# Ratio attention: each 128-column product issued as four products of 32 columns, with q in two fixed slots

## The chip, the cores and the metric

The kernel runs on one core of a Trainium2 chip. The metric is the time of one execution in device microseconds (us). The core has five engines that run side by side and meet at semaphores: TensorE (PE; its weight loads are listed apart, as PEld), VectorE (DVE), ScalarE (ACT), GpSimd (POOL) and SyncE (SP), which here issues the DMAs.

## The reference

The network is one attention layer with 16 heads of 16 dimensions over 4096 positions, followed by two layers of windowed attention and a gated MLP. Only the first attention is touched by the change. Its weights are a ratio of two products instead of a softmax:

```python
q = jax.nn.elu(q) + 1
k = jax.nn.elu(k) + 1
rot_q = apply_rope(q)
rot_k = apply_rope(k)
attn_num = jnp.einsum('bhid,bhjd->bhij', rot_q, rot_k)
attn_denom = jnp.einsum('bhid,bhjd->bhij', q, k)
attn_weights = attn_num / attn_denom
out = jnp.einsum('bhij,bhjd->bhid', attn_weights, v)
```

## The kernel before

The first stage projects x to q, k and v, splits every value of q and k (plain and rotated) into three bf16 parts and stores them as `qk_part0` to `qk_part2` in device memory. `ratio_attention` is the second stage and the longest. Per head it takes six pairs of parts (`QPART`, `KPART`), stacked over 96 partitions, so that one bf16 product with 96 rows gives a nearly exact fp32 result.

The work is cut into **bodies**: 16 heads times 8 chunks of 512 query columns, 128 bodies. A body goes through 32 **tiles** of 128 keys; two tiles are a **unit** (16 per body) and four are a **quad** (8 per body).

- PE makes, for each tile, a denominator (line 690, `ps_d`, from `qf` and `kf`) and a numerator (line 696, `ps_n`, from `qr` and `kr`). Both are bf16 products with 96 rows, 128 columns of weights and 512 columns of data.
- ACT takes the inverse square root of a unit's denominators (line 758), into a ring `y` of 8 units. The square of that is taken by POOL for 11 of the 16 units (line 672: units 0, 2, 3, 5, 6, 8, 9, 11, 12, 14, 15) and by ACT for the five others (line 766).
- DVE multiplies the numerator with it (line 794, `wt`, a ring of 8 tiles).
- PE multiplies `wt` with the values of the head pair (line 703, `values`, `ps_o`). These are fp32 products with 128 rows and only 32 columns of weights: the four tiles of a quad stand side by side in the four groups of 32 columns and write four groups of 32 partitions. An fp32 product is recorded as two weight loads and two passes.
- After a body DVE copies `ps_o` to `osb` (line 782, ahead of tile 5 of the next body), and SP stores it.

The order on PE is written out by hand and is the same in each of the 8 quads of a body: numerator, two denominators, two numerators, two denominators, numerator, and then the values of the quad before. The denominators run three units ahead of the numerators (`AHEAD`). A numerator waits until DVE is through with the tile three before it (`NRING` = 3 banks). In quad 1 the values also wait for DVE's copy.

SP loads the whole next head (24 DMAs of 128 KB, lines 627 to 631) into the other half of `qf`, `kf`, `qr` and `kr` once a head has begun, and then makes the eight stores of the head. PE reads q and k at addresses that it works out at run time from the loop's counter.

Of the kernel before, what the change touches and what calls it, by code (L numbers as in the profile page):

```python
# [9 lines left out]
BF16 = mybir.dt.bfloat16  # L10
ds = bass.ds

P = 128
# [563 lines left out]
def ratio_attention(nc, a, v_all, parts, groups_out):  # L577
# [3 lines left out]
    with ExitStack() as t:  # L581
# [6 lines left out]
        qf = sb("qf", [KROWS, 2 * N], BF16)  # L588
        kf = sb("kf", [KROWS, 2 * N], BF16)
        qr = sb("qr", [KROWS, 2 * N], BF16)  # L590
        kr = sb("kr", [KROWS, 2 * N], BF16)
# [7 lines left out]
        head_loaded = sem("head_loaded")  # L599
# [8 lines left out]
        LOADS = 4 * len(QPART)  # L608
# [16 lines left out]
        @block.sync  # L625
        def _(sp):
            def load_head(row, at):
                for (dst, f, qk, order) in ((qf, 0, 0, QPART), (kf, 0, 1, KPART), (qr, 1, 0, QPART), (kr, 1, 1, KPART)):
# [4 lines left out]
            def store(m, row, par, col):  # L633

                sp.wait_ge(out_copied, m + 2)
# [4 lines left out]
            def head(h, par, load_next):  # L640
                row, nxt = sp.snap(h * E), sp.snap(h * E + E)
                if load_next:

                    sp.wait_ge(num_done, h * (NC * TILES) + 1)
                    sp.wait_ge(head_loaded, h * (16 * LOADS) + 16 * LOADS)
                    load_head(nxt, (1 - par) * N)
                else:

                    sp.wait_ge(head_loaded, 16 * LOADS * H)
                    sp.sem_inc(head_loaded, 16 * LOADS)  # L650
                with sp.Fori(0, NC) as ic:
                    store(h * NC + ic, row, par, sp.snap(ic * CH))

            load_head(0, 0)
            with sp.Fori(0, H // 2 - 1) as h2:
                for par in range(2):
                    head(h2 * 2 + par, par, True)
            with sp.Fori(H // 2 - 1, H // 2) as h2:
                for par in range(2):
                    head(h2 * 2 + par, par, par == 0)  # L660
            sp.wait_ge(out_stored, 16 * GROUPS * BODIES + STORED0)
# [25 lines left out]
        def _(pe):  # L687
            def den(k_at, q_at, u):
                for j in (0, 1):
                    mm = nc.tensor.matmul(ps_d[:, u % 2, j, :], kf[:, ds(k_at + (2 * u + j) * P, P)], qf[:, ds(q_at, CH)],  # L690
                                          start=True, stop=True)
                mm.then_inc(den_done, 1)

            def numerator(n, k_at, q_at, tile):
                pe.wait_ge(w_ready, n * TILES + (bank_before(tile) + 1 + W0))
                nc.tensor.matmul(ps_n[:, tile % NRING, :],  # L696
                                 kr[:, ds(k_at + tile * P, P)], qr[:, ds(q_at, CH)],
                                 start=True, stop=True).then_inc(num_done, 1)
# [6 lines left out]

            pe.wait_ge(cleared, 2)
            pe.wait_ge(head_loaded, 16 * LOADS)

# [6 lines left out]
            with pe.Fori(0, BODIES) as n:  # L715
                at = n % (2 * NC)
                nxt = (n + 1) % (2 * NC)
                q_at, k_at = at * CH, (at // NC) * N
                q_nx, k_nx = nxt * CH, (nxt // NC) * N

                def ahead(u):
                    if u == UNITS:

                        pe.wait_ge(head_loaded, ((n + 1) // NC) * (16 * LOADS) + 16 * LOADS)

                    pe.wait_ge(rsqrt_done, n * UNITS + (u - 1 + RS0))
                    if u < UNITS:
                        den(k_at, q_at, u)
                    else:
                        den(k_nx, q_nx, u - UNITS)  # L730

                for quad in range(QUADS):
                    tile, u = GROUPS * quad, 2 * quad + AHEAD
                    numerator(n, k_at, q_at, tile)
                    ahead(u)
                    numerator(n, k_at, q_at, tile + 1)
                    numerator(n, k_at, q_at, tile + 2)
                    ahead(u + 1)
                    numerator(n, k_at, q_at, tile + 3)

                    pe.wait_ge(w_ready, n * TILES + (tile + W0))
                    if quad == 1:
                        pe.wait_ge(v_staged, n // PAIR + 1)
                        pe.wait_ge(out_copied, n + 1)
                    values((quad - 1) % QUADS)
# [1017 lines left out]
```

## Time and profile before

| | us |
|---|---|
| median of 3 runs | 5034.0 (5031.27 to 5038.87) |
| profiled execution, its own time | 5030.69 |
| span of its trace | 5028.9 |
| bodies of ratio attention, first to last copy of `osb` | 278.9 to 3195.5 |

The page of the profile gives busy times over the whole span: PE 94%, DVE 75%, ACT 69%, POOL 63%. These are averages over stages with different limits. The page's 40 slices show that POOL is busy over 90% up to about 3190 us and little after that, which is where ratio attention ends. The timeline of one engine gives start, length and number of instructions, and in square brackets how long the engine was idle before and what ended that. Matmuls are recorded with their latency and overlap; how fast PE goes is read from start to start.

### The profile page before, as it was taken

The numbers are of one execution on the slowest core, as the hardware profiler recorded it, in microseconds if no ns is written. First come the engines' busy times: TensorE is split into PE (matmuls) and PEld (weight loads), VectorE is DVE, ScalarE is ACT, GpSimd is POOL, SyncE is SP. The second block draws the span as 40 slices with busy tenths as digits, with TensorE's granted clock in tenths as the row PEclk, the third lists the DMA queues.
The fourth block names the chain that finished last, engine by engine and source line by source line (L and its number), as shares of the span: only waits on it lengthen the run. The fifth ranks groups of instructions, "written<-read, shape, count | busy, mean of one in ns | idle before, by whom it ended". The sixth has DMA issues, their size and how long they took to land. (4 is left out here: it accounts for less than half of the span.)

```text
span 5028.9 us, 103187 instructions
## 1 busy us (share of the span) xinstructions
PE 4738.2 (94%) x24954; PEld 1990.0 (40%) x24954; DVE 3796.7 (75%) x5638; ACT 3475.0 (69%) x4607; POOL 3173.3 (63%) x2078
## 2 busy tenths in 40 slices
PE   7689999999999999999999999679999898999899
PEld 4323333333333333333333333237677345777544
DVE  7778888888888888888888888656766235676433
ACT  5578888888888888888888888435555223555432
POOL 5779999999999999999999999422221102222110
PEclk9889999999999999999999999889999999999999
DMA  4532022022012102202202200320000000000000
GB/s 143 158 43 30 6 30 31 5 31 30 13 24 31 24 12 30 31 5 31 30 6 30 31 5 6 106 74 4 4 4 2 17 0 25 4 4 4 1 13 21
DMA packets 104103, 138.73 MB, mean 28 GB/s; under 512 B 41432, under 2 KB 77440, under 8 KB 97920
## 3 DMA queue, kind: packets, MB, share of 16 engines
q1 hardware_dynamic: 104064, 138.26, 13.5%
q8 instruction: 18, 0.29, 0.0%
q14 instruction: 21, 0.17, 0.0%
HBM read 92.05 MB, written 46.14 MB: 27 GB/s over the span
## 5 line engine op out<-in xcount | busy, mean ns | idle before, releaser
L672 POOL TENSOR_TENSOR y<-y 128x1024 f32<-128x1024 f32 x1408 | 2653.1, 1895 | 286.2 <-ACT y L758 262.1
L794 DVE TENSOR_TENSOR wt<-ps_n,y 128x512 f32<-128x512 f32 x4096 | 2541.9, 682 | 353.7 <-PE ps_n L696 311.6
L758 ACT ACTIVATE y<-ps_d 128x1024 f32<-128x1024 f32 x2048 | 2014.1, 1021 | 377.5 <-PE ps_d L690 372.2
L696 PE MATMUL ps_n<-qr,kr 96*128 x4096 | 1397.1, 382 | 0.0
L690 PE MATMUL ps_d<-qf,kf 96*128 (+1 forms) x4102 | 1224.5, 380 | 0.4 <-ACT y L758 0.4
L703 PE MATMUL ps_o<-wt,v_pair 128*32 128x512 f32 x8200 | 1092.5, 605 | 5.6 <-POOL v_pair L679 2.2
L696 PEld LDWEIGHTS ps_n<-qr,kr 96*128 x4096 | 395.5, 97 | 1295.7 <-issue 1045.9
L766 ACT ACTIVATE y<-y 128x1024 f32<-128x1024 f32 x640 | 673.2, 1052 | 0.0
L690 PEld LDWEIGHTS ps_d<-qf,kf 96*128 (+1 forms) x4102 | 399.8, 98 | 377.7 <-issue 50.2
L1280 ACT ACTIVATE wa_pr<-wa_sm,wa_mn 128x256 f32<-128x256 f32 x512 | 254.2, 498 | 324.3 <-DVE wa_mn L1363 324.3
L1107 POOL TENSOR_TENSOR wa_u<-wa_u,wa_vs 128x256 f32<-128x256 f32 x64 | 46.6, 729 | 660.8 <-DVE wa_vs L1331 660.8
L1150 PE MATMUL wa_ps_p<-w_qkv_l,wa_hst 128*128 128x512 f32 x768 | 370.1, 619 | 15.0 <-POOL wa_hst L1093 15.0
L1652 DVE SCALAR_TENSOR_TENSOR mlp_hm<-mlp_ps_a,b,mlp_ge 128x512 f32<-128x512 f32 x96 | 71.9, 749 | 322.8 <-PE mlp_ps_a L1535 314.8
L703 PEld LDWEIGHTS ps_o<-wt,v_pair 128*32 128x32 f32 x8200 | 161.4, 108 | 368.6 <-issue 263.3
L1613 ACT ACTIVATE mlp_ge<-mlp_ps_g,b 128x512 f32<-128x512 f32 x96 | 65.9, 687 | 338.0 <-PE mlp_ps_g L1535 338.0
L1488 POOL TENSOR_TENSOR mlp_sqsum<-mlp_sq 128x512 f32<-128x512 f32 x16 | 20.3, 1268 | 372.8 <-ACT mlp_sq L1590 372.8
L1191 PEld LDWEIGHTS wa_ps_ov<-wa_vv,wa_pT 128*128 128x128 f32 x2048 | 243.3, 192 | 30.8 <-issue 30.8
L1191 PE MATMUL wa_ps_ov<-wa_vv,wa_pT 128*128 (+1 forms) x2048 | 242.8, 272 | 1.1 <-issue 1.1
L1150 PEld LDWEIGHTS wa_ps_p<-w_qkv_l,wa_hst 128*128 128x128 f32 x768 | 138.1, 193 | 185.6 <-issue 185.6
L1535 PE MATMUL mlp_ps_g<-mlp_hn,w 128*128 128x512 f32 (+1 forms) x384 | 186.2, 608 | 7.5 <-DVE mlp_hn L1643 7.5
L1287 ACT ACTIVATE wa_pT<-wa_ps_t 128x1024 f32<-128x1024 f32 x128 | 131.1, 1025 | 87.1 <-PE wa_ps_t L1177 87.1
L1358 DVE TENSOR_TENSOR wa_sm<-wa_ps_sc,wa_masks 128x1024 f32<-128x1024 f32 x128 | 156.1, 1219 | 44.4 <-PE wa_ps_sc L1168 44.4
(155 smaller groups left out, 4063.5 us busy)
## 6 DMA issues: line engine op xcount, KB each, us to landing
qk_part<-p SPq DMA_DIRECT2D x48, 512.0 KB, 3.3
value_groups<-osb SPq DMA_DIRECT2D x512, 32.0 KB, 1.6
og<-value_groups SPq DMA_DIRECT2D x32, 512.0 KB, 7.4
qf<-qk_part SPq DMA_DIRECT2D x96, 128.0 KB, 4.4
kf<-qk_part SPq DMA_DIRECT2D x96, 128.0 KB, 7.7
qr<-qk_part SPq DMA_DIRECT2D x96, 128.0 KB, 10.9
kr<-qk_part SPq DMA_DIRECT2D x96, 128.0 KB, 14.2
xn<-in_L_attn_x SPq DMA_DIRECT2D x8, 512.0 KB, 4.7
```

Source lines behind the costliest of these rows:

```text
L672: nc.gpsimd.tensor_tensor(y[:, r], y[:, r], y[:, r], ALU.mult).then_inc(sq_pool, 1)
L690: mm = nc.tensor.matmul(ps_d[:, u % 2, j, :], kf[:, ds(k_at + (2 * u + j) * P, P)], qf[:, ds(q_at, CH)], start=True, stop=True)
L696: nc.tensor.matmul(ps_n[:, tile % NRING, :], kr[:, ds(k_at + tile * P, P)], qr[:, ds(q_at, CH)], start=True, stop=True).then_inc(num_done, 1)
L703: nc.tensor.matmul(ps_o[32 * g:32 * g + 32, :], v_pair[:, tile, :], wt[:, tile % WRING, :], start=(quad == 0), stop=(quad == QUADS - 1)).t ...
L758: nc.scalar.activation(y[:, u % YRING], ps_d[:, u % 2], ACT.Abs_reciprocal_sqrt).then_inc(rsqrt_done, 1)
L766: nc.scalar.activation(y[:, q % YRING], y[:, q % YRING], ACT.Square).then_inc(sq_act, 1)
L794: nc.vector.tensor_tensor(wt[:, tile % WRING, :], ps_n[:, tile % NRING, :], y[:, u % YRING, tile % 2, :], ALU.mult).then_inc(w_ready, 1)
L1150: mm = nc.tensor.matmul(ps_p[:, n, :], hst[:, par, k, :], w[:, k, n * INNER:(n + 1) * INNER], start=(k == 0), stop=(k == DH - 1))
L1191: mm = nc.tensor.matmul(ps_o[:, h // 2, (h % 2) * FD:(h % 2 + 1) * FD], pT[:, g, r * 2 + xx, slot, :], vv[:, ds(at[slot] + h * FD, FD)], s ...
L1280: nc.scalar.activation(pr[:, g, hh, :], sm[:, g, hh, :], ACT.Exp, bias=mn[:, g, hh:hh + 1], scale=-1.0, accum_out=den[:, par, h:h + 1]).th ...
L1358: nc.vector.tensor_tensor(sm[:, g].rearrange("p (r x) n -> p r x n", r=2), ps_s[:].rearrange("p r (x n) -> p r x n", x=2), bcast(bcast(mas ...
L1535: return nc.tensor.matmul((ps_g if n else ps_a)[at:at + size, x % 2, :], w1[:, k, n * HID + lo:n * HID + lo + size], hn[:, par, k, :], sta ...
```

## The change

Every denominator and every numerator becomes four products with 32 columns of weights each, one per column group, which write the four groups of 32 partitions of the same bank (`by_columns`); all four read the same 512 columns of data. The semaphore goes up with the last of the four. `values` is as it was.

q is no longer held for whole heads but in two slots of one chunk each, k in two halves as before. SP therefore loads q chunk by chunk (12 DMAs of 16 KB per body, once the body that used the slot has made its last numerator) and k head by head (12 DMAs of 128 KB). PE's loop is written out over head parity and slot, so that all addresses are constants: a loop of two bodies that runs three times per head, then two more bodies, for each of two heads.

```diff
@@ -585,10 +585,10 @@
-        qf = sb("qf", [KROWS, 2 * N], BF16)
-        kf = sb("kf", [KROWS, 2 * N], BF16)
-        qr = sb("qr", [KROWS, 2 * N], BF16)
-        kr = sb("kr", [KROWS, 2 * N], BF16)
+        qf = sb("qf", [KROWS, 2, CH], BF16)
+        kf = sb("kf", [KROWS, 2, N], BF16)
+        qr = sb("qr", [KROWS, 2, CH], BF16)
+        kr = sb("kr", [KROWS, 2, N], BF16)
...
-        head_loaded = sem("head_loaded")
+        k_loaded = sem("k_loaded")
+        q_loaded = [sem("q_loaded0"), sem("q_loaded1")]
...
-        LOADS = 4 * len(QPART)
+        LOADS = 16 * 2 * len(QPART)
+        COLS = P // GROUPS
...
+            def load(dst, order, qk, row, col, n, done):
+                for f in range(2):
                     for g, part in enumerate(order):
                         rows = parts[part][2 * (2 * f + qk):2 * (2 * f + qk) + 2].rearrange("m p n -> (m p) n")
-                        sp.dma_start(dst[g * E:(g + 1) * E, ds(at, N)], rows[ds(row, E), :]).then_inc(head_loaded, 16)
+                        sp.dma_start(dst[f][g * E:(g + 1) * E, :], rows[ds(row, E), ds(col, n)]).then_inc(done, 16)
+
+            def load_k(h, par):
+                load((kf[:, par], kr[:, par]), KPART, 1, sp.snap(h * E), 0, N, k_loaded)
+
+            def load_q(h, col, slot):
+                load((qf[:, slot], qr[:, slot]), QPART, 0, h, col, CH, q_loaded[slot])
+
+            def store(n, row, par, col):
...
+            def next_q(n, slot, row, col):
+                sp.wait_ge(num_done, n * TILES + TILES)
+                sp.wait_ge(q_loaded[slot], (n // 2) * LOADS + LOADS)
+                load_q(row, col, slot)
...
+            def head(h, par, more):
+                row = sp.snap(h * E)
+                if more:
                     sp.wait_ge(num_done, h * (NC * TILES) + 1)
-                    sp.wait_ge(head_loaded, h * (16 * LOADS) + 16 * LOADS)
-                    load_head(nxt, (1 - par) * N)
-                else:
-
...
+                with sp.Fori(0, NC // 2 - 1) as i:
+                    for slot in range(2):
+                        n = sp.snap(h * NC + i * 2 + slot)
+                        next_q(n, slot, row, sp.snap(i * (2 * CH) + (2 + slot) * CH))
+                        store(n, row, par, sp.snap(i * (2 * CH) + slot * CH))
...
+                    if more:
+                        next_q(n, slot, sp.snap(h * E + E), slot * CH)
...
+                    store(n, row, par, (NC - 2 + slot) * CH)
+
+            load_q(0, 0, 0)
+            load_k(0, 0)
+            load_q(0, CH, 1)
...
-            def den(k_at, q_at, u):
+            def by_columns(out, stationary, at, moving):
+                for g in range(GROUPS):
+                    mm = nc.tensor.matmul(out[COLS * g:COLS * (g + 1)], stationary[:, at + COLS * g:at + COLS * (g + 1)], moving,
+                                          start=True, stop=True)
+                return mm
+
+            def den(par, slot, u):
                 for j in (0, 1):
-                    mm = nc.tensor.matmul(ps_d[:, u % 2, j, :], kf[:, ds(k_at + (2 * u + j) * P, P)], qf[:, ds(q_at, CH)],
-                                          start=True, stop=True)
+                    mm = by_columns(ps_d[:, u % 2, j, :], kf[:, par], (2 * u + j) * P, qf[:, slot])
                 mm.then_inc(den_done, 1)
 
-            def numerator(n, k_at, q_at, tile):
-                pe.wait_ge(w_ready, n * TILES + (bank_before(tile) + 1 + W0))
-                nc.tensor.matmul(ps_n[:, tile % NRING, :],
-                                 kr[:, ds(k_at + tile * P, P)], qr[:, ds(q_at, CH)],
-                                 start=True, stop=True).then_inc(num_done, 1)
+            def numerator(nt, par, slot, tile):
+                pe.wait_ge(w_ready, nt + (bank_before(tile) + 1 + W0))
+                by_columns(ps_n[:, tile % NRING, :], kr[:, par], tile * P, qr[:, slot]).then_inc(num_done, 1)
...
+            def body(h, i2, par, slot, last):
+
+                n = pe.snap(h * NC + i2 * 2 + slot)
+                nt = pe.snap(n * TILES)
+                nu = pe.snap(n * UNITS)
+                par_nx, slot_nx = (1 - par if last else par), 1 - slot
+
+                def ahead(u):
+                    if u == UNITS:
+                        pe.wait_ge(q_loaded[slot_nx], ((n + 1) // 2) * LOADS + LOADS)
+                        if last:
+                            pe.wait_ge(k_loaded, (h + 1) * LOADS + LOADS)
+                    pe.wait_ge(rsqrt_done, nu + (u - 1 + RS0))
+                    if u < UNITS:
+                        den(par, slot, u)
+                    else:
+                        den(par_nx, slot_nx, u - UNITS)
...
-            pe.wait_ge(head_loaded, 16 * LOADS)
+            pe.wait_ge(q_loaded[0], LOADS)
+            pe.wait_ge(k_loaded, LOADS)
...
-            with pe.Fori(0, BODIES) as n:
-                at = n % (2 * NC)
-                nxt = (n + 1) % (2 * NC)
-                q_at, k_at = at * CH, (at // NC) * N
-                q_nx, k_nx = nxt * CH, (nxt // NC) * N
...
+            with pe.Fori(0, H // 2) as h2:
+                for par in range(2):
+                    h = pe.snap(h2 * 2 + par)
+                    with pe.Fori(0, NC // 2 - 1) as i2:
+                        for slot in range(2):
+                            body(h, i2, par, slot, False)
+                    for slot in range(2):
+                        body(h, NC // 2 - 1, par, slot, slot == 1)
             pe.wait_ge(w_ready, BODIES * TILES + W0)
             values(QUADS - 1)
```

PE's order at the seam of two quads of a body (`ps_n` numerators, `ps_o` values, `ps_d` denominators; ISA and REGISTER_ALU are work on registers), before:

```order
L696 MATMUL ps_n<-qr,kr 128x512
L703 MATMUL ps_o<-wt,v_pair 32x512 x4
L695 REGISTER_ALU
L696 REGISTER_ALU
L696 MATMUL ps_n<-qr,kr 128x512
L726 REGISTER_ALU
L690 ISA
L690 MATMUL ps_d<-qf,kf 128x512
L690 ISA
L690 MATMUL ps_d<-qf,kf 128x512
```

and the same place now:

```order
L714 MATMUL ps_n<-qr,kr 32x512 x4
L730 MATMUL ps_o<-wt,v_pair 32x512 x4
L724 REGISTER_ALU
L714 MATMUL ps_n<-qr,kr 32x512 x4
L745 REGISTER_ALU
L714 MATMUL ps_d<-qf,kf 32x512 x8
```

The sequence of products is the same; each of 128 columns is four of 32, and the register work for addresses is gone.

SP's order at the start of a head, where the next operands are loaded, before:

```order
L645 ISA
L631 ISA
L631 DMA qf<-qk_part 16x4096 x6
L631 ISA
L631 DMA kf<-qk_part 16x4096 x6
L631 ISA
L631 DMA qr<-qk_part 16x4096 x6
L631 ISA
L631 DMA kr<-qk_part 16x4096 x6
L651 UNCONDITIONAL_BRANCH
L651 ISA
L638 ISA
```

and now:

```order
L656 ISA
L633 ISA
L633 DMA kf<-qk_part 16x4096 x6
L633 ISA
L633 DMA kr<-qk_part 16x4096 x6
L658 UNCONDITIONAL_BRANCH
L658 ISA
L649 ISA
L633 ISA
L633 DMA qf<-qk_part 16x512 x6
L633 ISA
L633 DMA qr<-qk_part 16x512 x6
```

Only k is loaded ahead of the loop over the head's bodies; the loads of q have moved into that loop, ahead of each body's four stores.

## Rows read from the trace of the kernel before

**Rows 1.** The page: busy times by engine; a queue of instruction loads (count, MB).

```profile
PE 4738.2 (94%) x24954; PEld 1990.0 (40%) x24954; DVE 3796.7 (75%) x5638; ACT 3475.0 (69%) x4607; POOL 3173.3 (63%) x2078
q8 instruction: 18, 0.29, 0.0%
```

**Rows 2.** Busy us (instructions) in a stretch: PE, PEld, DVE, ACT, POOL; clock, DMA share, GB/s.

```profile
1800.00:2200.00 400.00, 399.23 (x2248) 121.20 (x2245) 357.28 (x580) 351.89 (x369) 364.55 (x195) 1.00 0.15 22
```

**Rows 3.** PE's timeline over one quad: start us, length us, instructions.

```profile
1516.49 0.38 PE L696 MATMUL ps_n<-qr,kr 96*128 x1
1516.80 1.06 PE L703 MATMUL ps_o<-wt,v_pair 128*32 128x512 f32 x8
1517.80 0.39 PE L696 MATMUL ps_n<-qr,kr 96*128 x1
1518.02 0.59 PE L690 MATMUL ps_d<-qf,kf 96*128 x2
1518.45 0.59 PE L696 MATMUL ps_n<-qr,kr 96*128 x2
...
1519.32 0.38 PE L696 MATMUL ps_n<-qr,kr 96*128 x1
```

**Rows 4.** The same values by pass, their weight loads, and the values after DVE's copy.

```profile
1516.80 0.64 PE L703 MATMUL ps_o<-wt,v_pair 128*32 128x512 f32 x4
1517.25 0.61 PE L703 MATMUL ps_o<-wt,v_pair 128*32 128x512 f32 x4
1516.80 0.16 PEld L703 LDWEIGHTS ps_o<-wt,v_pair 128*32 128x32 f32 x8 [0.36 <-issue]
...
1511.14 1.06 PE L703 MATMUL ps_o<-wt,v_pair 128*32 128x512 f32 x8
```

**Rows 5.** PE's timeline in window attention: fp32 throughout, 64-row and 128-row products.

```profile
3506.45 0.60 PE L1168 MATMUL wa_ps_sc<-wa_kT,wa_qT 64*128 64x256 f32 x4
...
3506.67 0.38 PE L1168 MATMUL wa_ps_sc<-wa_kT,wa_qT 64*128 64x256 f32 x2
3506.98 0.70 PE L1150 MATMUL wa_ps_p<-w_qkv_l,wa_hst 128*128 128x512 f32 x1
...
3510.09 0.59 PE L1150 MATMUL wa_ps_p<-w_qkv_l,wa_hst 128*128 128x512 f32 x1
3510.52 0.22 PE L1191 MATMUL wa_ps_ov<-wa_vv,wa_pT 128*128 x1
```

**Rows 6.** DVE's timeline, from one copy of osb to the next.

```profile
1510.40 0.68 DVE L782 COPY osb<-ps_o 128x512 f32<-128x512 f32 x1
...
1518.38 2.48 DVE L794 TENSOR_TENSOR wt<-ps_n,y 128x512 f32<-128x512 f32 x4 [0.34 <-PE ps_n L696]
...
1529.75 2.48 DVE L794 TENSOR_TENSOR wt<-ps_n,y 128x512 f32<-128x512 f32 x4 [0.35 <-PE ps_n L696]
1532.58 0.69 DVE L794 TENSOR_TENSOR wt<-ps_n,y 128x512 f32<-128x512 f32 x1 [0.35 <-PE ps_n L696]
1533.19 0.68 DVE L782 COPY osb<-ps_o 128x512 f32<-128x512 f32 x1
```

**Rows 7.** POOL's timeline over the same body.

```profile
1511.25 7.65 POOL L672 TENSOR_TENSOR y<-y 128x1024 f32<-128x1024 f32 x4 [0.93 <-ACT y L758]
1519.84 13.26 POOL L672 TENSOR_TENSOR y<-y 128x1024 f32<-128x1024 f32 x7 [0.94 <-ACT y L758]
```

**Rows 8.** A group of instructions by line: count, busy us, mean ns, idle before.

```profile
L703 PEld LDWEIGHTS ps_o<-wt,v_pair 128*32 128x32 f32 x8200 | 161.4, 108 | 368.6 <-issue 263.3 <-DVE osb L782 60.1 <-DVE wt L794 45.2
```

**Rows 9.** SP's last first-head loads, PE's first wait, a store's size and landing us.

```profile
248.97 2.74 SPq L631 DMA_DIRECT2D kr<-qk_part  x6
...
267.76 1.93 PE L710 MATMUL ps_o<-wt,v_pair 128*32 128x512 f32 x8 [39.34 <-DMA kr<-qk_part]
...
value_groups<-osb SPq DMA_DIRECT2D x512, 32.0 KB, 1.6
```

**Rows 10.** POOL's copy of the values, once per two heads (min/median/max ns).

```profile
L679 POOL COPY v_pair<-v_all x8: 1037/1039/1040, 278.1 to 2832.9; 128x1024 f32 x8
```

More of the change, by code:

```diff
@@ L626, in _ @@
         def _(sp):
-            def load_head(row, at):
-                for (dst, f, qk, order) in ((qf, 0, 0, QPART), (kf, 0, 1, KPART), (qr, 1, 0, QPART), (kr, 1, 1, KPART)):
+            def load(dst, order, qk, row, col, n, done):
+                for f in range(2):
                     for g, part in enumerate(order):
                         rows = parts[part][2 * (2 * f + qk):2 * (2 * f + qk) + 2].rearrange("m p n -> (m p) n")
-                        sp.dma_start(dst[g * E:(g + 1) * E, ds(at, N)], rows[ds(row, E), :]).then_inc(head_loaded, 16)
-            def store(m, row, par, col):
-                sp.wait_ge(out_copied, m + 2)
+                        sp.dma_start(dst[f][g * E:(g + 1) * E, :], rows[ds(row, E), ds(col, n)]).then_inc(done, 16)
[4 more added lines that the diff above has]
+            def store(n, row, par, col):
+                sp.wait_ge(out_copied, n + 2)
                 for g in range(GROUPS):
@@ L638, in store @@
                     sp.dma_start(groups_out[g, ds(row, E), ds(col, CH)], osb[at:at + E, :]).then_inc(out_stored, 16)
-            def head(h, par, load_next):
-                row, nxt = sp.snap(h * E), sp.snap(h * E + E)
-                if load_next:
-                    sp.wait_ge(num_done, h * (NC * TILES) + 1)
-                    sp.wait_ge(head_loaded, h * (16 * LOADS) + 16 * LOADS)
-                    load_head(nxt, (1 - par) * N)
-                else:
[L649 to L652, printed above, removed]
@@ L704, in values @@
                                      start=(quad == 0), stop=(quad == QUADS - 1)).then_inc(av_done, 1)
+            def body(h, i2, par, slot, last):
[13 more added lines that the diff above has]
+                        den(par_nx, slot_nx, u - UNITS)
+                for quad in range(QUADS):
+                    tile, u = GROUPS * quad, 2 * quad + AHEAD
+                    numerator(nt, par, slot, tile)
+                    ahead(u)
+                    numerator(nt, par, slot, tile + 1)
+                    numerator(nt, par, slot, tile + 2)
+                    ahead(u + 1)
+                    numerator(nt, par, slot, tile + 3)
+                    pe.wait_ge(w_ready, nt + (tile + W0))
+                    if quad == 1:
+                        pe.wait_ge(v_staged, n // PAIR + 1)
+                        pe.wait_ge(out_copied, n + 1)
+                    values((quad - 1) % QUADS)
             pe.wait_ge(cleared, 2)
-            pe.wait_ge(head_loaded, 16 * LOADS)
+            pe.wait_ge(q_loaded[0], LOADS)
+            pe.wait_ge(k_loaded, LOADS)
             for g in range(GROUPS):
@@ L714, in _ @@
                 den(0, 0, u)
-            with pe.Fori(0, BODIES) as n:
-                at = n % (2 * NC)
-                nxt = (n + 1) % (2 * NC)
-                q_at, k_at = at * CH, (at // NC) * N
-                q_nx, k_nx = nxt * CH, (nxt // NC) * N
[L721 to L745, printed above, removed]
+            with pe.Fori(0, H // 2) as h2:
[4 more added lines that the diff above has]
+                            body(h, i2, par, slot, False)
+                    for slot in range(2):
+                        body(h, NC // 2 - 1, par, slot, slot == 1)
             pe.wait_ge(w_ready, BODIES * TILES + W0)
```

14 lines of the change are left out of this document (11 added, 3 removed).

## The prediction, made before the changed kernel was run

> **What bounds the kernel now.** I read the page first, then the busy times by stretch, then PE's timeline start to start, and only then the timelines of the engines behind it. PE is busy 94% of the span, but that is an average [rows 1]. Inside ratio attention PE is busy 399.2 us of 400, POOL 364.6, DVE 357.3, ACT 351.9, at the full granted clock, 2.4 GHz [rows 2]. So PE sets the pace there, and the next engine is only 9% behind: whatever PE saves beyond that goes into other waits. One body lasts 1533.19 - 1510.40 = 22.79 us [rows 6], and 128 of them make up 58% of the execution.
>
> The reader is to see in PE's timeline what a quad is made of. Two denominators in a row take 1518.45 - 1518.02 = 0.43 us, so a 128-column product costs 0.216. But from the last numerator to the values it is 0.31 (1516.49 to 1516.80), 0.09 more than a product needs; and from the values to the next numerator 1.00 (1516.80 to 1517.80), although two fp32 passes of 0.43 are 0.86 [rows 3]. The first pass takes 0.45 and not 0.43 (1516.80 to 1517.25), because the four weight loads ahead of it are not hidden [rows 4], and the first numerator after the values shows 0.01 of the same (1517.80 to 1518.02 is 0.22) [rows 3].
>
> What are the 0.09? In window attention all is fp32, and there the same gap stands where 64-row products give way to 128-row ones: 0.22 from pair to pair of the 64-row products (3506.45 to 3506.67), then 0.31 to the first 128-row product; between two different 128-row products it is 0.43 (3510.09 to 3510.52), one pass and no more [rows 5]. So the gap goes with the shape of the array's tiles, not with the data type or with the change of operands. A quad has two such seams.
>
> **The change, part by part.**
>
> *The seams.* After the change all products of the stage use tiles of 32 columns, so neither seam has a change of shape. A quad is now 2.83 us (1516.49 to 1519.32 [rows 3]). Without the seams it is eight products and two passes: 8 x 0.216 + 2 x 0.43 = 2.585. That takes 0.245 us off PE's work in a quad, 1.96 in a body.
>
> *Four products for one.* This holds only if four 32-column products run side by side in the time of one. The trace has no bf16 product of 32 columns. The nearest rows are the values: four of them lie within 0.64 us, where one after another at 0.43 would take over 1.7; the next pass of all four comes 0.45 later, and their eight weight loads lie in 0.16 us though one takes 0.108 [rows 4, 8]. A full 128-column fp32 pass takes 0.43 [rows 5], so four narrow ones overlap almost wholly. The second four weight loads are issued while the first pass is running (they lie within 0.16 us of a pass of 0.45), so loads ahead of a running product in the same columns do happen. Bounds for a product: 0.216 with full overlap; 0.216 + 0.108 = 0.32 if a load of 0.108 [rows 8] comes on top; 0.43 if a bf16 stream in this form is no faster than the fp32 pass. I take 0.216, as the fp32 rows overlap to within 0.02 of a pass.
>
> By the Trainium skill ("TensorE: Matmul & The Clock Gate", Measured speedup vs the span model) four tiles packed by rows gave 3.07 times, not 4. That would make a product 0.216 x 4 / 3.07 = 0.28, an estimate, a quad 3.1 and the sum some 5300. The values of this trace speak against it: 4 x 0.43 in 0.45 is a factor of 3.8 with the load exposed and 4 without.
>
> *What is late next.* I follow one body from the first start of the denominators of unit 11 (PE, 1518.02 [rows 3]). POOL begins to square that unit 1.82 later (1519.84), and then does seven squares without a pause, 13.26 / 7 = 1.894 each [rows 7]. The fifth is unit 0 of the next body, so it ends at 1.82 + 5 x 1.894 = 11.29. DVE uses it at 1529.75 - 1518.02 = 11.73 [rows 6]: 0.44 to spare. Four quads shorter by 0.245 bring that use forward to 10.75, so DVE now waits. A semaphore takes 0.06 (the copy ends at 1510.40 + 0.68 = 1511.08, the values that wait for it start at 1511.14 [rows 4, 6]); the square is late by 11.29 + 0.06 - 10.75 = 0.60. PE has some slack: its numerator of tile 3 needs the product of tile 0 to have ended, and in the quad shown that ends at 1518.38 + 0.69 + 0.06 = 1519.13, 0.19 ahead of the numerator at 1519.32 [rows 3, 6]. So PE loses 0.60 - 0.19 = 0.41, and that numerator starts at 10.75 + 0.94 + 0.41 = 12.10. From 11.35 on DVE works without a pause, 0.60 a product ((2.48 - 0.69) / 3 [rows 6]). Its copy is sixth: it starts at 14.35 and ends at 15.03, while PE, after one product, the values and eight products, would start the values of quad 1 at 12.10 + 9 x 0.216 + 0.86 = 14.90 and has to wait until 15.09: 0.19. The numerator of tile 10 in quad 2 needs DVE's product of tile 7, and loses another 0.08 by the same count. Before, a body had 22.79 - 8 x 2.83 = 0.15 of such losses, 0.05 of it an estimate for the loop's end. New body: 8 x 2.585 + 0.05 + 0.41 + 0.19 + 0.08 = 21.41. POOL does not stop it there: from unit 5 to unit 9 it needs 4 x 1.9 = 7.6, and three quads give 7.75. So a body gains 22.79 - 21.41 = 1.38, of the 1.96 that PE saves.
> Bounds: POOL alone needs 11 x 1.894 = 20.8 a body, a gain of 1.96; and nothing if the seams stay. 127 bodies: 175 us, between 0 and 249.
>
> *POOL's copy of the values* (1.04 us, eight times [rows 10]) no longer finds a pause of 0.93 but one of about 0.4: +0.6 x 8 = 5 us at most; I take 3.
>
> *The start.* PE's first product waits for the 24th load (267.76 [rows 9]). Now it needs 12 small and 12 large ones. Issues are 2.74 / 6 = 0.46 us apart, so 24 of them began at 248.97 + 2.74 - 24 x 0.46 = 240.7 and had landed 27 us later: 1.1 us per large load. Now 5.5 us of small issues and 12 x 1.1 = 13 of large loads, with some 3 for the first to land, make 21.5: -6, between -9 and 0.
>
> *SP's loads in the loop.* Each body now issues 12 loads ahead of its four stores: 12 x 0.46 = 5.5 us, and a load half as large as a 32 KB store should land as fast, in 1.6 us [rows 9]: 7 us. q is asked for at the end of a body and needed in quad 6 of the next (where the denominators of the body after begin), six quads and a half or 17 us later. The stores queue behind them on SP, and DVE needs them a body later. Nothing; if that cover of 10 us were gone, PE would wait in quad 6 of each body.
>
> *PE's loop.* The loop of two bodies has some 1,400 instructions where the old one had 375. The page shows 0.29 MB of instruction loads in all [rows 1], so no loop of before was loaded again. Whether the long one is, no row tells. It jumps back 2 x 16 + 7 = 39 times. Bounds: nothing, or a 32 KB landing of 1.6 us each [rows 9], 62 us; I take 15, nearer to nothing, since no jump of before costs anything visible.
> The Trainium skill ("Runtime: NRT & Kernel Launch", Instruction fetch mechanics) holds a taken branch outside the loaded pages for a stall, and gives PE room for 2,048 instructions. The inner loop would fit, the outer would not. No run here shows it.
>
> Sum: 5030.7 - 175 + 3 - 6 + 15 = 4868 on the profiled execution, which is 3.3 below the median of the runs: **4871**.
>
> **The rivals.**
> 1. *The products do not overlap fully* (slower). Place: every product on PE. If the weight loads are exposed, a product is 0.32, a quad 8 x 0.32 + 0.86 = 3.42 and a body 27.4: 5031 + 4.6 x 127 = 5615. At the rate of the fp32 pass (0.43) a quad is 4.3 and the time near 6500. It decides from 0.247 us a product on, where a quad is 2.83 again. For it: four times as many loads and products, and one stream read four times at full rate, which no row shows. Against: the values, which overlap almost wholly [rows 4]. 0.15 in all: 0.08 for exposed loads, 0.04 for the slow stream, 0.03 for a loss between 0.247 and 0.32 (the side on which the Trainium skill's factor above lies).
> 2. *The seams stay* (it does not do what it says): the drain belongs to the step between bf16 and fp32 after all. Rows 5 speak against it. Then only the start changes: 5028 to 5045. 0.06.
> 3. *Half the gain goes* into jumps (the full 62 us) or into one seam that stays (8 x 0.12 a body, 120 us of 175): 4920 to 5000, about 4950. 0.15.
> 4. *The chain from POOL is looser* than I reckon and a body comes down to 20.8 to 21.1: 4800 to 4830. 0.07.
>
> **How the numbers follow.** My forecast, 4830 to 4920, has 0.57. Faster by over 0.2% (10 us, about what a measurement of this kernel can tell from no change): 0.57 + 0.15 + 0.07 = 0.79; within: 0.06; slower: 0.15. The range reaches from rival 4 to the seams that stay, 4795 to 5040, and leaves out little but rival 1.
>
> **What would show it.** In the trace of the changed kernel: a quad of some 2.6 us, with 0.22 from numerator to values and 0.86 to 0.88 from values to numerator; the four starts of a product within 0.03; PE below 99% busy in the stage, waiting for DVE, and DVE for POOL at tile 0; body 21.4; first product near 261. Wrong would be: products further apart than 0.22 (rival 1), 0.31 and 1.00 as before (rival 2), gaps of a microsecond or more on PE once in two bodies with more than 1 MB of instruction loads (rival 3).

## The result, and the profile after

The changed kernel takes **4882.66 us** (median of 4 runs, 4877.3 to 4888.16); the kernel before, beside it, 5032.64 (5030.94 to 5038.87). The ratio is 0.97, 95% interval 0.9688 to 0.9712. The profiled execution took 4879.12, its trace spans 4877.3 us.

The page, to be held against [rows 1]:

```profile
PE 4565.6 (94%) x49548; PEld 2192.2 (45%) x49548; DVE 3791.8 (78%) x5638; ACT 3444.5 (71%) x4607; POOL 3152.6 (65%) x2078
q8 instruction: 207, 3.39, 0.3%
```

Busy times in the window 1800 to 2200 and in its first 190 us, with the columns of [rows 2]:

```profile
1800.00:2200.00 400.00, 394.38 (x5916) 157.11 (x5912) 375.17 (x610) 365.83 (x388) 381.14 (x205) 1.00 0.16 28
1800.00:1990.00 190.00, 189.23 (x2852) 74.59 (x2848) 180.99 (x295) 176.27 (x187) 183.00 (x99) 1.00 0.14 25
```

Twice as many products, and PE is busy for 173 us less. In the first window it falls from 399.2 to 394.4 of 400 while the three engines behind it rise by 14 to 18 us. Most of that idle time, 3.9 us, is one jump of PE's loop (shown below). In the second window, which has no such jump, PE is still busy for 99.6%: a product is recorded for 0.39 us though the next follows after 0.22, so that a wait of up to 0.2 us is hardly seen in the busy time. It is seen from start to start. The instruction queue loads 3.39 MB where it loaded 0.29.

PE's timeline over one quad, as in [rows 3]:

```profile
1800.56 0.39 PE L714 MATMUL ps_n<-qr,kr 96*32 96x512 bf16 x4
1800.78 0.60 PE L714 MATMUL ps_d<-qf,kf 96*32 96x512 bf16 x8
1801.21 0.60 PE L714 MATMUL ps_n<-qr,kr 96*32 96x512 bf16 x8
1801.64 0.60 PE L714 MATMUL ps_d<-qf,kf 96*32 96x512 bf16 x8
1802.07 0.39 PE L714 MATMUL ps_n<-qr,kr 96*32 96x512 bf16 x4
1802.29 1.03 PE L730 MATMUL ps_o<-wt,v_pair 128*32 128x512 f32 x8
1803.15 0.39 PE L714 MATMUL ps_n<-qr,kr 96*32 96x512 bf16 x4
```

Four products of 32 columns take the 0.22 us that one of 128 took (1800.56 to 1800.78). From the numerator to the values it is 0.22 and no longer 0.31; from the values to the numerator 0.86 and no longer 1.00. The quad is 1803.15 - 1800.56 = 2.59, where it was 2.83.

DVE's timeline from copy to copy, as in [rows 6]:

```profile
1806.60 3.12 DVE L832 TENSOR_TENSOR wt<-ps_n,y 128x512 f32<-128x512 f32 x5 [0.36 <-POOL y L696]
1809.64 0.68 DVE L820 COPY osb<-ps_o 128x512 f32<-128x512 f32 x1
1810.23 11.93 DVE L832 TENSOR_TENSOR wt<-ps_n,y 128x512 f32<-128x512 f32 x19
1822.50 5.07 DVE L832 TENSOR_TENSOR wt<-ps_n,y 128x512 f32<-128x512 f32 x8 [0.34 <-PE ps_n L714]
1827.94 3.12 DVE L832 TENSOR_TENSOR wt<-ps_n,y 128x512 f32<-128x512 f32 x5 [0.36 <-POOL y L696]
1830.98 0.68 DVE L820 COPY osb<-ps_o 128x512 f32<-128x512 f32 x1
```

A body is 1830.98 - 1809.64 = 21.34 us; it was 22.79. Eight quads of 2.59 would be 20.72, so 0.62 a body is lost. PE's weight loads show where (loads that waited for another engine):

```profile
1807.34 0.10 PEld L714 LDWEIGHTS ps_n<-qr,kr 96*32 96x32 bf16 x4 [0.41 <-DVE wt L832]
...
1810.37 0.16 PEld L730 LDWEIGHTS ps_o<-wt,v_pair 128*32 128x32 f32 x8 [0.49 <-DVE osb L820]
...
1820.38 0.12 PEld L714 LDWEIGHTS ps_d<-qf,kf 96*32 96x32 bf16 x8 [0.54 <-ACT y L796]
```

The idle in brackets also holds the time in which products still run; what counts is how far the next product starts behind its place in an undisturbed quad. That is 0.09 at tile 3's numerator (1807.34), 0.21 at the values behind the copy (1810.37), and **0.22 at the denominators of unit 14** (1820.38). The rest is 0.06 at tile 10's numerator and a few hundredths of exposed loads. The third wait was not in the prediction. ACT's and POOL's timelines explain it, and the first:

```profile
1817.44 1.03 ACT L796 ACTIVATE y<-ps_d 128x1024 f32<-128x1024 f32 x1 [0.51 <-PE ps_d L714]
1818.36 1.05 ACT L804 ACTIVATE y<-y 128x1024 f32<-128x1024 f32 x1
1819.31 2.91 ACT L796 ACTIVATE y<-ps_d 128x1024 f32<-128x1024 f32 x3
1822.11 1.05 ACT L804 ACTIVATE y<-y 128x1024 f32<-128x1024 f32 x1
1823.06 1.93 ACT L796 ACTIVATE y<-ps_d 128x1024 f32<-128x1024 f32 x2
```

```profile
1818.55 13.06 POOL L696 TENSOR_TENSOR y<-y 128x1024 f32<-128x1024 f32 x7 [0.56 <-ACT y L796]
```

ACT takes the root of unit 11 (1817.44), squares unit 10 (1818.36), and only then takes the root of unit 12 (1819.31 to 1820.33), which frees the bank for unit 14's denominators. POOL squares units 11, 12, 14, 15, 0, 2 and 3 in a row, 13.06 / 7 = 1.866 each; unit 0, the fifth, ends at 1818.55 + 5 x 1.866 = 1827.88 and DVE starts on it at 1827.94.

Last, the outermost jump of PE's loop. The first row is PE's timeline behind one of them:

```profile
2001.89 0.40 PE L714 MATMUL ps_n<-qr,kr 96*32 96x512 bf16 x4 [3.90 <-issue]
```

The instructions of two lines, the branches of the outer (L776) and of the inner loop (L779), with their count, min/median/max in ns, and first and last start:

```profile
L776 PEldq COMPARE_BRANCH  x8: 78/3889/4828, 611.0 to 3039.9; - x8
...
L779 PEldq COMPARE_BRANCH  x48: 76/215/262, 312.2 to 2997.2; - x48
```

The outer loop jumps back seven times (its eighth branch falls through), and each jump takes 3.8 to 4.8 us, 29.5 together. The inner loop's branches take 0.2, and the steps they stand in are no longer than others.

PE does not always come back at full speed. Behind five of the seven jumps, after PE has stood still for some 4 us, the granted clock falls from 2.4 to 1.2 GHz for a stretch of 3.4 to 6.8 us; nowhere else in the stage does it fall. This is the stretch behind the jump above, with the columns of [rows 2]:

```profile
2003.20:2006.40 3.20, 3.20 (x26) 1.34 (x22) 1.88 (x3) 1.69 (x2) 1.89 (x1) 0.50 0.11 27
```

The two steps without the low clock are longer than their branch alone makes them by 0.3 us, the five with it by 1.0 to 2.0: some 6 us in all, an estimate from these differences.

From first to last copy, span against span:

| term, us | forecast | measured |
|---|---|---|
| 127 bodies (22.79 to 21.41, or to 21.34) | -175 | -184 |
| POOL's copy of the values, jumps, other uneven steps | +3 +15 | +37 |
| start (first copy 278.9 to 274.2) | -6 | -5 |
| the last body and what follows the stage | 0 | 0 |
| sum | -163 | -152 |

The 37 is the time by which steps between copies exceed the common one, 38.8, less 1.9 that the kernel before had (0.28 in each of the seven steps in which POOL copies the values). Of the 38.8, 37.6 lie in the seven steps with a jump. The steps in which POOL copies follow right behind these, and six of the seven are no longer than the common one.

### The profile page after: what moved, and what is told of

It reads as the page before. It is cut to its first block and busy times, and to the rows that moved or that the text cites. A ratio compares the mean times of both kernels' runs of the same rounds, so it can differ in the third digit from the quotient of the medians.

```text
span 4877.3 us, 146762 instructions
## 1 busy us (share of the span) xinstructions
PE 4565.6 (94%) x49548; PEld 2192.2 (45%) x49548; DVE 3791.8 (78%) x5638; ACT 3444.5 (71%) x4607; POOL 3152.6 (65%) x2078
## 3 DMA queue, kind: packets, MB, share of 16 engines
q8 instruction: 207, 3.39, 0.3%
## 5 line engine op out<-in xcount | busy, mean ns | idle before, releaser
L714 PE MATMUL ps_n<-qr,kr 96*32 96x512 bf16 x16384 | 1435.4, 381 | 24.1 <-issue 23.9
L714 PE MATMUL ps_d<-qf,kf 96*32 96x512 bf16 x16408 | 1250.3, 380 | 6.7 <-ACT y L796 0.4
L730 PE MATMUL ps_o<-wt,v_pair 128*32 128x512 f32 x8200 | 1071.2, 596 | 6.5 <-DVE osb L820 0.8
L714 PEld LDWEIGHTS ps_n<-qr,kr 96*32 96x32 bf16 x16384 | 431.1, 94 | 871.5 <-DVE wt L832 607.3
L714 PEld LDWEIGHTS ps_d<-qf,kf 96*32 96x32 bf16 x16408 | 427.1, 96 | 621.5 <-issue 276.2
L730 PEld LDWEIGHTS ps_o<-wt,v_pair 128*32 128x32 f32 x8200 | 241.1, 111 | 202.2 <-DVE osb L820 63.0
```

What stands on the lines that cost most here:

```text
L714: mm = nc.tensor.matmul(out[COLS * g:COLS * (g + 1)], stationary[:, at + COLS * g:at + COLS * (g + 1)], moving, start=True, stop=True)
L730: nc.tensor.matmul(ps_o[32 * g:32 * g + 32, :], v_pair[:, tile, :], wt[:, tile % WRING, :], start=(quad == 0), stop=(quad == QUADS - 1)).t ...
```

## Experiments

A ratio to the kernel before is given where a kernel was run more than once. "Excess" is what uneven steps add over a common body.

### Whole products, everything else as changed

```diff
             def by_columns(out, stationary, at, moving):
-                for g in range(GROUPS):
-                    mm = nc.tensor.matmul(out[COLS * g:COLS * (g + 1)], stationary[:, at + COLS * g:at + COLS * (g + 1)], moving,
-                                          start=True, stop=True)
-                return mm
+                return nc.tensor.matmul(out, stationary[:, at:at + P], moving, start=True, stop=True)
```

> The changed kernel with its products whole again (128 columns), all else as changed: q in slots, loads in the loop, PE's loop written out. Seams: a quad is back at 2.83 us with 0.31 and 1.00 around the values, a body at 22.8; the earlier start stays (5 us), and seven jumps back of the outer loop may cost up to 4 us each where they hide behind nothing: 5020 to 5060. Rival, that the gain came from the slots, from constant addresses or from the smaller loads: near 4880.

Measured: 5045.94 us beside 5034.73, ratio 1.0023 (1.0013 to 1.0032), as expected. A body is 22.73, the excess 30. So the loops, the addresses and the loads of q alone make the kernel 0.2% slower; the whole gain is in the split. PE's timeline has both seams back, 0.31 and 0.99:

```profile
1801.63 0.38 PE L713 MATMUL ps_n<-qr,kr 96*128 96x512 bf16 x1
1801.94 1.06 PE L727 MATMUL ps_o<-wt,v_pair 128*32 128x512 f32 x8
1802.93 0.39 PE L713 MATMUL ps_n<-qr,kr 96*128 96x512 bf16 x1
```

### Only the denominators, or only the numerators, in 32 columns

```diff
+            def whole(out, stationary, at, moving):
+                return nc.tensor.matmul(out, stationary[:, at:at + P], moving, start=True, stop=True)
...
-                by_columns(ps_n[:, tile % NRING, :], kr[:, par], tile * P, qr[:, slot]).then_inc(num_done, 1)
+                whole(ps_n[:, tile % NRING, :], kr[:, par], tile * P, qr[:, slot]).then_inc(num_done, 1)
```

> Only the denominators in four products of 32 columns, the numerators whole. The order in a quad is numerator, two denominators, two numerators, two denominators, numerator, values: the shape changes six times where it changed twice. Seams: each costs 0.12 us as it did before (0.245 for two), so a quad is 2.585 + 6 x 0.12 = 3.3, a body 26.5, the time 5500, between 5350 and 5600. Rival, that the gap belongs to the step between bf16 and fp32: still two of those in a quad, 2.83, near 5030. Rival, that narrow products gain something of their own: below 5030.

```diff
-                    mm = by_columns(ps_d[:, u % 2, j, :], kf[:, par], (2 * u + j) * P, qf[:, slot])
+                    mm = nc.tensor.matmul(ps_d[:, u % 2, j, :], kf[:, par, (2 * u + j) * P:(2 * u + j + 1) * P], qf[:, slot], start=True, stop=True)
```

> Only the numerators in four products of 32 columns, the denominators whole. Numerators and values now have one shape, so the two seams at the values are gone, but there are four new ones between numerators and denominators. Seams: a quad is 2.585 + 4 x 0.12 = 3.07, a body 24.6, the time 5260, between 5180 and 5330, and from the last numerator to the values it is 0.22. Rival, that the gap belongs to the step between bf16 and fp32: 0.31 and 1.00 at the values as before, a quad of 2.83, near 5030.

Measured: 5474.11 and 5241.17 (one run each), both within what was expected. With the denominators alone in 32 columns a quad has six changes of shape, with the numerators alone four. PE's timeline with the denominators alone:

```profile
1801.01 0.39 PE L719 MATMUL ps_n<-qr,kr 96*128 96x512 bf16 x1
1801.33 0.61 PE L714 MATMUL ps_d<-qf,kf 96*32 96x512 bf16 x8
1801.88 0.60 PE L719 MATMUL ps_n<-qr,kr 96*128 96x512 bf16 x2
1802.41 0.62 PE L714 MATMUL ps_d<-qf,kf 96*32 96x512 bf16 x8
1802.96 0.39 PE L719 MATMUL ps_n<-qr,kr 96*128 96x512 bf16 x1
1803.28 1.07 PE L733 MATMUL ps_o<-wt,v_pair 128*32 128x512 f32 x8
```

Bf16 numerator to bf16 denominators is now 0.32 (1801.01 to 1801.33), and two products 0.53 to 0.55 where they take 0.43 without a change. Nothing changes there but the number of columns, so the seam is the shape's and not the data type's, and rival 2 falls. With the numerators alone, the step from the bf16 numerator to the fp32 values, now of the same shape, is 0.23. Over four kernels a body is 21.34, 22.73, 24.23 and 26.15 us for 0, 2, 4 and 6 seams a quad; from 2 to 6 that is 3.42 / 32 = **0.107 us a seam**. Below two seams a body no longer falls by as much (1.39 for 16 seams, 0.087 each), because the other waits come in. Half the change would have been worse than none.

### Two products of 64 columns

```diff
-        COLS = P // GROUPS
+        COLS = P // 2
...
-                for g in range(GROUPS):
+                for g in range(2):
```

> Each product in two of 64 columns instead of four of 32. Seams: 64 columns are another shape than the 32 of the values, so both seams of a quad stay: 2.83, a body of 22.8, 5020 to 5060. Rival, that it is enough for the products to be split by columns: a body near 21.4, about 4880.

Measured: 5083.22 (one run), 23 above the range that was expected; body 22.85, excess 46. Behind each of the seven jumps the granted clock was 1.2 GHz for 6.8 us. The pair of 64 columns also runs in 0.22 to 0.24 us, but the step from numerator to values is 0.31 and back 1.00, as with 128:

```profile
1801.30 0.38 PE L714 MATMUL ps_n<-qr,kr 96*64 96x512 bf16 x2
1801.61 1.06 PE L730 MATMUL ps_o<-wt,v_pair 128*32 128x512 f32 x8
1802.61 0.41 PE L714 MATMUL ps_n<-qr,kr 96*64 96x512 bf16 x2
```

It is the same shape as the values' that counts, not a narrow one.

### PE's heads written out

```diff
...
-            with pe.Fori(0, H // 2) as h2:
-                for par in range(2):
-                    h = pe.snap(h2 * 2 + par)
-                    with pe.Fori(0, NC // 2 - 1) as i2:
-                        for slot in range(2):
-                            body(h, i2, par, slot, False)
+            for h in range(H):
+                par = h % 2
+                with pe.Fori(0, NC // 2 - 1) as i2:
                     for slot in range(2):
-                        body(h, NC // 2 - 1, par, slot, slot == 1)
+                        body(h, i2, par, slot, False)
+                for slot in range(2):
+                    body(h, NC // 2 - 1, par, slot, slot == 1)
```

> The changed kernel with PE's outer loop over pairs of heads written out, so that the seven long jumps back are gone; the inner loop of two bodies stays. In the changed kernel eight steps between bodies, one per pair of heads, are 4.2 to 6.5 us longer than the 21.34 of the others (seven of them in steady state), and the branch there takes 3.8 to 4.8 us instead of 0.2. Jumps: 38 us gone, 4840 to 4850. Rival, that the step is due to POOL's copy of the values at the same place: nothing changes, 4880.

With the head a plain number, the counters of the last two bodies are plain numbers too.

Measured: **4858.14** (4853.63 to 4860.84) beside 5030.57, ratio 0.9656 (0.964 to 0.9673), 8 above the range that was expected. This is the fastest of the kernels that compute everything, some 20 us ahead of the changed one by the traces' first to last copies (2749.0 against 2768.5). The body is the same, 21.33; no branch of PE takes over 0.3 us any more. Its page still shows megabytes of instruction loads:

```profile
q8 instruction: 184, 3.01, 0.3%
```

So loading instructions in a row costs little, jumping back over a long stretch costs much. The excess fell to 20 and not to the few us that were expected. Five of the seven steps in which POOL copies the values are 1.05 to 1.14 longer; before, each was 0.28 longer. The two others are 26.1 and 25.0, and in each PE stands still for about 2 us with no engine to wait for. This is the first of them:

```profile
1320.35 0.39 PE L714 MATMUL ps_d<-qf,kf 96*32 96x512 bf16 x4
1322.66 0.40 PE L714 MATMUL ps_d<-qf,kf 96*32 96x512 bf16 x4 [1.93 <-issue]
```

The trace's DMA packets show what lies beside both gaps: an instruction load of 16 KB that comes late. One begins at 1319.58, 13.9 us after the one before it, and has landed at 1321.24; the other begins at 1666.89, after 15.1 us, and has landed at 1668.60. PE goes on 1.4 us after each landing. Where PE runs into new code such loads come some 8 us apart, and no other two in a row there over 12.8. Behind both gaps, and nowhere else in this stage, the granted clock is 1.2 GHz for 3.4 us. Four loads that come 12.6 to 12.7 us after the one before go with four of the other uneven steps, which are 0.6 to 1.4 longer. In the same kernel with six squares on ACT (below) no load comes over 13.2 us after the one before, no gap of PE reaches 1.5 us, and the excess is 9. So the gaps go with late instruction loads. Ahead of the two late ones the core's DMA moves the next head's k; whether that delays them was not tested.

### Six squares on ACT

The intent was to break POOL's chain ahead of tile 0, in the changed kernel, in the kernel before and in the one with the heads written out:

```diff
-ACT_SQ = (1, 4, 7, 10, 13)
+ACT_SQ = (1, 4, 7, 9, 12, 14)
```

> The changed kernel with six squares of 16 on ACT (units 1, 4, 7, 9, 12, 14) and ten on POOL. POOL's chain: the run that makes unit 0 late is broken, DVE no longer waits 0.36 for it, and a body falls to 20.9 to 21.1: 4825 to 4855. POOL's load alone falls to 10 x 1.89 = 18.9 a body, ACT's rises to 20.4. Rival, that PE and DVE are the limit now, at 21.3 with the wait for the copy: no change, 4880. Rival, that ACT, now at 20.4 of 21.3, makes the denominators late: above 4885.

> The kernel before with the same six squares on ACT. There PE is busy 99.8% of the stage, and POOL's chain has 0.4 us to spare at its tightest place, so nothing changes: 5030 to 5036. If it becomes faster, PE was not alone in setting the pace before; if slower, ACT's longer list is what delays.

> Both steps together: outer loop written out and six squares on ACT. If the two are independent, the gains add: 38 from the jumps and 30 to 55 from POOL's chain, 4790 to 4815. If both act on the same slack (the stall at the jump lets POOL run ahead, which the chain then lacks), less than the sum.

Measured, in this order: 4883.7 (ratio 0.9707, 0.9691 to 0.9724), 5057.72 (1.0054, 1.0037 to 1.0071) and 4863.44 (0.967, 0.9654 to 0.9686), where 4825 to 4855, 5030 to 5036 and 4790 to 4815 were expected. None of the three came out as the theory wanted. In the changed kernel DVE no longer waits for POOL in the stage, but PE waits for ACT twice a body:

```profile
1804.97 0.12 PEld L714 LDWEIGHTS ps_d<-qf,kf 96*32 96x32 bf16 x8 [0.55 <-ACT y L796]
...
1807.74 0.12 PEld L714 LDWEIGHTS ps_d<-qf,kf 96*32 96x32 bf16 x8 [0.49 <-ACT y L796]
```

A body is 21.42 instead of 21.34. Even in the kernel before, PE's timeline has one pair of denominators late by 0.25 (0.68 from start to start, where 0.43 is the rule), and its body rises from 22.79 to 22.99:

```profile
1513.17 0.59 PE L696 MATMUL ps_n<-qr,kr 96*128 x2
1513.85 0.60 PE L690 MATMUL ps_d<-qf,kf 96*128 x2
```

ACT is busy 365.8 us of 400 in the changed kernel and 380.5 with six squares, but what it loses is order, not sum: a square in the wrong place holds up the next root, and PE waits for that.

### One square less on ACT, on POOL, on both

To see what each wait is worth, one square was nearly left out at a time: of the unit, only 8 columns of each tile are squared and the rest is left unsquared. For ACT it is unit 10, for POOL unit 14.

```diff
-                        nc.scalar.activation(y[:, q % YRING], y[:, q % YRING], ACT.Square).then_inc(sq_act, 1)
+                        few = y[:, q % YRING, :, 0:8] if q == 10 else y[:, q % YRING]
+                        nc.scalar.activation(few, few, ACT.Square).then_inc(sq_act, 1)
```

```diff
-                nc.gpsimd.tensor_tensor(y[:, r], y[:, r], y[:, r], ALU.mult).then_inc(sq_pool, 1)
+                few = y[:, r, :, 0:8] if u == 14 else y[:, r]
+                nc.gpsimd.tensor_tensor(few, few, few, ALU.mult).then_inc(sq_pool, 1)
```

> The changed kernel, but ACT's square of unit 10 is taken of 8 columns per tile only and so costs almost nothing; the rest of that unit is left unsquared. The changed kernel loses 0.22 us a body where the second denominators of quad 5 wait for ACT, which has this square in the way. Theory (the waits stand behind one another): that wait goes, but tile 0 of the next body then comes 0.22 earlier, POOL's chain of squares from unit 11 does not, and DVE's wait for POOL grows from 0.28 to 0.50 and PE's loss there from 0.09 to about 0.31; body 21.30 to 21.40, time 4872 to 4890. Rival (the losses are separate): body 21.12, time about 4855.

> The changed kernel, but POOL's square of unit 14 is taken of 8 columns per tile only, so the chain of squares before tile 0 is some 1.8 us shorter; the rest of that unit is left unsquared. Theory: DVE no longer waits for POOL at tile 0 and the 0.09 us that PE loses at tile 3 goes; the 0.22 for ACT in quad 5 stays, and the 0.21 at the values after the copy stays too, as DVE's own queue sets it. Body 21.20 to 21.28, time 4862 to 4876. Rival (the copy's wait hangs on POOL as well): body 21.04 to 21.10, time 4842 to 4852.

> Both of the edits at once: unit 10 on ACT and unit 14 on POOL squared in 8 columns per tile only, the rest of both units left unsquared. Theory (the waits stand behind one another): only now does the ACT wait's 0.22 us come off the body, beside the 0.09 of POOL: 21.00 to 21.06, time 4835 to 4850, that is more than the two edits give apart. Rival (separate losses): the sum of what the two edits give apart, to within 0.03 us a body.

Measured: 4873.0, 4873.43 and 4850.31 (one run each; the starts of these kernels differ by up to 5 us, so the bodies tell more): 21.30, 21.34 and 21.11 us. Apart the two edits give 0.04 and nothing; together 0.23. So the waits stand behind one another, as the theory had it, though the size of the gain was 0.05 to 0.1 smaller than expected, and the second edit gave nothing at all, where 0.06 to 0.14 was expected. The first edit shows the theory at work: PE's wait for ACT is gone, and what PE loses at tile 3 grows from 0.09 to 0.28 (0.31 was expected). POOL's timeline without the square of unit 14 tells why:

```profile
1512.75 3.96 POOL L697 TENSOR_TENSOR y<-y 128x1024 f32<-128x1024 f32 x3 [0.56 <-ACT y L797]
1518.36 7.45 POOL L697 TENSOR_TENSOR y<-y 128x1024 f32<-128x1024 f32 x4 [1.64 <-ACT y L797]
```

POOL is 1.6 us early, and then waits that long for ACT's root of unit 15. It starts on that unit 1518.36 - 1512.75 = 5.61 after unit 11; with all squares in place it was 3 x 1.866 = 5.60. In the changed kernel POOL's queue and ACT's root (1823.06 + 1.02 = 1824.08 in the timeline above, POOL's turn at 1824.15) come within a tenth of each other. DVE's wait at tile 0 has two causes at once, POOL's queue and ACT's root, and not even both edits remove it: in the third kernel POOL waits for ACT 1.46, DVE for POOL still 0.36, PE loses 0.10 at tile 3, and only PE's wait for ACT is gone.

### POOL's three squares in a row at another place

On the kernel with the heads written out, ACT's squares were moved so that POOL's run of three units lies at 7, 8 and 9, four quads away from the copy:

```diff
-ACT_SQ = (1, 4, 7, 10, 13)
+ACT_SQ = (0, 3, 6, 10, 13)
```

> The kernel with PE's heads written out, and ACT's five squares are those of units 0, 3, 6, 10 and 13 instead of 1, 4, 7, 10 and 13, so POOL's three squares in a row are those of units 7, 8 and 9 and no longer of 14, 15 and 0. Theory (a chain of latencies: denominators of unit 15, ACT's root, POOL's squares of 15 and 0, and right behind the late tile 0 comes the copy): DVE is on time at tile 0, so the 0.09 us at tile 3 and the 0.21 at the values after the copy go; at the new place (tile 18) DVE has no copy to make for four quads and loses PE at most 0.09 to 0.15; the 0.22 for ACT in quad 5 stays. Body 21.10 to 21.25 against 21.33, time 4828 to 4848. Rival (the waits form again elsewhere, as with six squares on ACT, because ACT and POOL have nothing to spare in any order): body 21.33 or more, time 4855 or more.

Measured: 4900.16 (4898.95 to 4901.71) beside 5031.98, body 21.64, where 4828 to 4848 was expected. The rival holds: slower than in the old order, by 0.3 us a body. DVE is indeed no longer late at tile 0. But it waits 0.40 for POOL in the middle of the body, the copy's wait is still there, and PE waits for ACT three times a body:

```profile
1503.38 0.12 PEld L714 LDWEIGHTS ps_d<-qf,kf 96*32 96x32 bf16 x8 [0.16 <-ACT y L796]
...
1511.65 0.12 PEld L714 LDWEIGHTS ps_d<-qf,kf 96*32 96x32 bf16 x8 [0.52 <-ACT y L796]
...
1515.11 0.16 PEld L730 LDWEIGHTS ps_o<-wt,v_pair 128*32 128x32 f32 x8 [0.50 <-DVE osb L820]
...
1519.88 0.12 PEld L714 LDWEIGHTS ps_d<-qf,kf 96*32 96x32 bf16 x8 [0.48 <-ACT y L796]
```

The two other orders that were run are both worse than the one there was. Whether a third gets the 0.6 us a body back was not tried.

## Why the prediction was right, and where not

- **The seams**: a quad of 2.585 was forecast, 2.59 measured, with 0.22 and 0.86 at the places named. That they belong to the shape is now shown by the kernels with 4 and 6 of them.
- **Four products for one**: full overlap, 0.216. Rival 1 and its bounds of 0.32 and 0.43 fall. The Trainium skill ("TensorE: Matmul & The Clock Gate", Measured speedup vs the span model) has a speedup of 3.07 for four tiles packed by rows, which made an estimated quad of 3.1. The trace differs here: in this steady stream four products of 32 columns take the time of one of 128, and the quad is 2.59.
- **What is late next**: the body was forecast at 21.41 and is 21.34, but the terms differ. At tile 3 PE loses 0.09, not 0.41: POOL's seven squares in a row take 1.866 each and not 1.894 (one alone lasts 1.895 in both kernels; where none has to wait they start 1.85 to 1.89 apart), and tile 0 itself comes 0.22 later, because of a wait that the step did not have, PE's for ACT's root of unit 12. The step counted POOL as the only engine behind; it reckoned from ACT's starts of before as though ACT could follow any pace. Missed: 0.22. Too much: 0.32. The copy's wait (0.19 forecast, 0.21 measured) and tile 10 (0.08, 0.06) were right. That two errors nearly cancel is luck: the body agrees better than its terms. The sign named for these waits, PE busy for less than 99%, is met only in a window with a jump (98.6%); without one it is 99.6%, with the waits in it.
- **POOL's copy**: forecast +3 with 5 at most. In the changed kernel six of its seven steps show nothing, so the term is rather the -1.9 that the kernel before had there. That the jump right ahead of them lets POOL catch up is likely, as with the heads written out five of these steps show 1.05 to 1.14 each.
- **PE's loop**: the step that failed in size. It spread 15 us over 39 jumps; 32 of these, the inner ones, cost nothing to be seen, and the seven outer ones 29.5 - 7 x 0.2 = 28, and some 6 more through the low clock behind five of them, which the sum did not have. A landing of 1.6 us was too low a price for one jump. The loads were over 1 MB, as rival 3 had it, but the gaps came once in sixteen bodies, not once in two. The Trainium skill ("Runtime: NRT & Kernel Launch", Instruction fetch mechanics) holds a jump out of the loaded pages for a stall and the loads of a run straight on for mostly hidden. The branches of 3.8 to 4.8 us against 0.2 agree, and so does the kernel with 3.01 MB and no long branch, but for the late loads, two of which stop PE for about 2 us each.
- **The start**: -6 forecast, -4.7 measured. From the first issue to PE's first product it is 263.60 - 244.13 = 19.5 us where it was 267.76 - 240.70 = 27.1, so the loads give 7.6; but in this execution the first stage, which the change does not touch, let them begin 3.4 later. Over the kernels of the study that share this start the first copy lies between 269 and 275, so the term is good to some 3 us.
- **Rivals**: 1 and 2 fall with the quad of 2.59; of 3 a part came true (28 us of branches and some 6 of low clock, no seam); 4 does not hold, POOL's chain still stops DVE.
- **SP's loads**: forecast at nothing; inside the stage PE waits for no load of q.

Together: -163 forecast, -152 measured, the 11 between them made of 9 more from the bodies and 19 more given to uneven steps, with 1 at the start.

## What to carry to other kernels

Look at PE start to start where products of different tile shapes meet. A change costs about 0.11 us here, and splitting a 128-column product into four of 32 costs nothing in itself, provided that all neighbours have that shape: half the change is slower than none. When the bound engine gets faster, follow every engine behind it through its own order, and not only the busiest; and when code is written out for constant addresses, count how far each loop jumps back. A high busy share of the bound engine does not mean that it never waits: PE loses 0.62 us of each body of 21.34 and is busy for 99.6%.

## What was not expected of the hardware

- A jump back over PE's outer loop takes 3.8 to 4.8 us (3.3 to 3.9 with whole products, when the loop has fewer instructions), and over the inner loop of two bodies 0.2.
- Behind five of the seven jumps, in each of which PE stands still for some 4 us, the granted clock is 1.2 GHz for 3.4 to 6.8 us, which costs some 6 us in all.
- With no long jump, PE's code is loaded 16 KB at a time as it runs. Where such a load began 13.9 or 15.1 us after the one before it, PE stood still for 2 us and went on 1.4 us after the load had landed.
- Two causes can meet at one wait within a tenth of a us: taking 1.6 us from POOL's queue changed DVE's wait for it, 0.36, by nothing.
